# A transformer layer on eight cores: the first batch's maxima added by matmuls with a one-hot tile, later weight loads, all weight scaling on ScalarE, and new orders

## The chip, the cores and the metric

The kernel runs on the eight cores of one Trainium2 chip. Each core works on its own four of 32 batches, with no exchange between cores, and all execute the same program. A core has five engines with a queue each: TensorE (matrix products into PSUM), VectorE, ScalarE and GpSimd (element-wise work), and SyncE, which only issues DMAs. ScalarE's queue issues some DMAs too. The metric is the time on the device of the slowest core, in us.

## The reference

Per batch of 256 tokens with 128 features: multi-head attention with 16 heads of 8 features, keys and values out of a shared projection, and a rotary part of 32 features that all heads share; a layer norm; a mixture of eight experts of which two are picked per token, beside a shared expert; a second layer norm.

```python
c_kv = x @ W_kv_down
k_rope = rotary(c_kv @ W_k_rope); q_rope = rotary(x @ W_q_rope)
k, v, q = heads(c_kv @ W_k_up), heads(c_kv @ W_v_up), heads(x @ W_q)
scores = (q k^T + q_rope k_rope^T) / sqrt(8 + 32), causal
x = layernorm(x + softmax(scores) v @ W_o)
h = gelu(x Wu[e]);  y[e] = h Wd[e]          # 8 experts and the shared one
x = layernorm(x + shared + sum of the two picked y[e] with their weights)
```

## The kernel before

Every product is made of three half-precision products (high times high, high times low, low times high), so most operands exist as a high and a low part; the steps named `..._lo` and `split_...` make the low parts by a subtraction.

Each engine executes a list of steps that is written out by hand (`PE_ORDER`, `ACT_ORDER`, `DVE_ORDER` for VectorE, `POOL_ORDER` for GpSimd, `SP_ORDER` for SyncE). An entry is `step:batch:part`, in TensorE's list with `@` and the PSUM bank (of seven) that it fills. An engine goes through its list strictly in order, waits at each step for semaphores, and TensorE also waits until the earlier contents of the bank have been read. So a late step holds everything that is behind it in its list.

For each batch the attention goes so:

- `down_project`, `project_qk`, `project_rope`, `project_v` on TensorE. VectorE's `rotate` and an `add_rope` make the rotary rows; `round_rope` and `split_rope` write their high and low part into `rope_rows`.
- `stacks` holds, for each head, 122 rows whose product over the partitions is a score: 96 rotary rows, equal for all heads, which `spread_rope` copies in (for batches 2 and 3 only for four heads, and a DMA, `spread_rows`, copies them on to the other twelve); 24 rows of the head's own q and k, brought by the DMAs of `stack_heads`; two rows for the maxima.
- `max_group` (twelve in a batch) makes causal scores in one layout, and VectorE's `reduce_max` takes the negative maximum of each row. `transpose_max` turns the maxima by a product with the identity, ScalarE's `copy_max` and VectorE's `split_max` write their high and low part into `max_rows`, and the DMAs of `stack_max` put these as rows 120 and 121 into `stacks`; a row of ones stands against them (`load_ones`). Batch 0 goes in two pieces of eight heads, the other batches in one.
- `score_group` (twelve in a batch, 256 columns for each of two heads or 128 for each of four) makes the scores in the other layout, out of 122 rows and so less the maximum. ScalarE's `exp_group` takes the exponential, GpSimd's `mask_group` masks, `values_step` multiplies by the values, `copy_av`, `transpose_av`, `normalise`, `transpose_attn` and `project_out` finish.

Then come, for each batch, a norm, the router, and nine experts with `up`, `gelu` (ScalarE), `split_hidden` (VectorE or GpSimd), `down` and `add_expert` (VectorE). The expert weights come in six loads (`load_wide`, 384 KB each); each is scaled (`wide_scale`, three on GpSimd and three on ScalarE), rounded (`wide_hi`, ScalarE) and split (`wide_lo`, five on GpSimd and one on VectorE). `load_tokens` brings the tokens again for the first sum.

The code of `score_group` has a second way already, for the batches that `MAX_DIRECT` lists (none here): 120 rows of `stacks`, and a second matmul onto the same bank that adds a head's maxima out of `max_rows`, with a one-hot column of `selector` as its weights. The prologue on GpSimd fills `selector` although nothing reads it here.

## Time and profile before

| | us |
|---|---|
| median of three runs | 142.34 (142.34 to 142.54) |
| profiled execution | 142.53 |
| span of its slowest core, first to last instruction | 140.5 |
| busy: TensorE, ScalarE, VectorE, GpSimd | 117.7, 105.0, 99.1, 89.4 |
| mean granted clock of TensorE on that core | 0.959 |

The profile is of one execution, on its slowest core; the other seven have spans of 137.0 to 140.4. Between the span and the time lie 2.0 us that no instruction fills. Busy times are of the whole span. Matmuls are pipelined, so a busy TensorE is not one at its peak. A granted clock of 1 stands for 2.4 GHz, one of 0.5 for 1.2 GHz.

### The profile page before, as it was taken

To read this page: it belongs to the slowest core of one execution; us is meant where nothing else is said; L and a number is where in the kernel's file an instruction comes from. 1 tells how busy PE (TensorE), PEld (TensorE's weight loads), DVE (VectorE), ACT (ScalarE), POOL (GpSimd) and SP (SyncE) were. 2 spreads that over 40 slices of the span, in tenths; PEclk is the share of its full clock that TensorE was granted. 3 is DMA by queue.
4 is the path that set the end of the run, shared out by engine and by line. 5 is a ranking of instruction groups with operands and counts; after the bars stand their busy time and mean duration, and the time that the engine had idled before them with its cause. 6 is when DMAs were issued, how large, how long until landed. Compare 5 with 4: busy or idle time off the path is not lost.

```text
span 140.5 us, 3941 instructions; the slowest of 8 cores (137.0 to 140.5 us)
## 1 busy us (share of the span) xinstructions
PE 117.7 (84%) x1480; PEld 91.4 (65%) x1480; DVE 99.1 (71%) x274; ACT 105.0 (75%) x210; POOL 89.4 (64%) x162
## 2 busy tenths in 40 slices
PE   7868848560899969989999999999999999999900
PEld 5446625430566647647656767999699999999900
DVE  0488999995398877786342424899998787748850
ACT  4356769991358398987999999991899966999122
POOL 7895213000694569999998975475498848466732
PEclk9999999997579999999999999999999999999985
DMA  5704558985999791000000000000001000100011
GB/s 120 207 26 71 66 69 90 94 157 139 222 224 337 230 226 45 15 0 0 5 5 0 5 2 5 0 0 5 2 5 37 0 5 0 42 0 0 5 40 37
DMA packets 6004, 8.90 MB, mean 63 GB/s; under 512 B 674, under 2 KB 4514, under 8 KB 5986
## 3 DMA queue, kind: packets, MB, share of 16 engines
q1 hardware_dynamic: 5338, 7.87, 25.9%
q10 hardware_dynamic: 648, 0.79, 3.1%
q8 instruction: 12, 0.20, 0.6%
q14 instruction: 6, 0.05, 0.1%
HBM read 4.13 MB, written 0.52 MB: 33 GB/s over the span
## 4 chain that ended last, share of the span: by engine, by line
PE 35%; POOL 22%; DVE 18%; issue 13%; DMA 7%; ACT 2%; ACTq 1%; POOLq 0%; DVEq 0%
PE banks L620 25%; DMA wide_in<-w_up 7%; DVE xT_in L1159 7%; POOL probs L977 5%; PE avbank L745 5%; POOL wide_lo L422 5%; POOL wide_in L1022 5%; PE banks L722 3%; DVE neg_max L1067 2%; POOL v_pad L964 2%; PE banks L754 1%; DVE hid_lo L449 1%; DVE stacks L501 1%; DVE rope_products L1061 1%; POOL rstd L999 1%
## 5 line engine op out<-in xcount | busy, mean ns | idle before, releaser
L1067 DVE TENSOR_REDUCE neg_max<-banks 128x2 f32<-128x512 f32 (+1 forms) x48 | 30.4, 682 | 7.7 <-PE banks L689 7.6
L449 POOL TENSOR_TENSOR hid_lo<-wide_in,hid_hi 128x512 f16<-128x512 f32 x19 | 22.3, 1182 | 12.4 <-ACT wide_in L927 12.3
L880 ACT ACTIVATE probs<-banks 128x512 f32<-128x512 f32 x48 | 24.9, 603 | 6.9 <-PE banks L722 6.9
L926 ACT ACTIVATE hid_hi<-banks 128x512 f16<-128x512 f32 x36 | 24.0, 666 | 3.4 <-PE banks L620 3.3
L977 POOL TENSOR_SCALAR_AFFINE_SELECT probs<-probs 128x256 f32<-128x256 f32 (+1 forms) x48 | 22.8, 504 | 5.2 <-ACT probs L880 5.0
L620 PE MATMUL banks<-wide_hi,hid_lo 128*128 128x128 f16 x144 | 24.8, 219 | 0.0
L620 PE MATMUL banks<-wide_lo,hid_hi 128*128 128x128 f16 x144 | 24.8, 219 | 0.0
L620 PE MATMUL banks<-wide_hi,hid_hi 128*128 128x128 f16 x144 | 24.8, 219 | 0.0
L927 ACT ACTIVATE wide_in<-banks 128x512 f32<-128x512 f32 x36 | 24.3, 675 | 0.0
L1159 DVE SCALAR_TENSOR_TENSOR xT_in<-banks,gates,xT_in 128x128 f32<-128x128 f32 x64 | 19.6, 345 | 6.0 <-PE banks L620 3.9
L620 PE MATMUL banks<-x1T_hi,wide_hi 128*128 128x256 f16 x72 | 19.7, 273 | 0.0
L620 PE MATMUL banks<-x1T_hi,wide_lo 128*128 128x256 f16 x72 | 19.6, 273 | 0.0
L620 PE MATMUL banks<-x1T_lo,wide_hi 128*128 128x256 f16 x72 | 19.6, 273 | 0.0
L685 PE MATMUL banks<-causal,ident_bf 128*128 128x256 bf16 (+1 forms) x48 | 15.9, 331 | 4.0 <-DMA stacks<-qk 1.4
L689 PE MATMUL banks<-stacks 120*128 120x128 f16 (+1 forms) x128 | 18.6, 257 | 0.0
L722 PE MATMUL banks<-stacks 122*128 122x128 f16 (+1 forms) x128 | 13.6, 250 | 5.1 <-DMA stacks<-max_rows 5.1
L449 DVE TENSOR_TENSOR hid_lo<-wide_in,hid_hi 128x512 f16<-128x512 f32 x17 | 12.8, 761 | 4.7 <-ACT wide_in L927 4.6
L745 PE MATMUL avbank<-probs,v_pad 128*32 128x256 f32 (+1 forms) x256 | 15.1, 334 | 0.9 <-POOL probs L977 0.8
L722 PEld LDWEIGHTS banks<-stacks 122*128 122x128 f16 x128 | 9.9, 98 | 8.3 <-issue 7.0
L1022 POOL TENSOR_SCALAR wide_in<-wide_in 128x768 f32<-128x768 f32 x3 | 6.4, 2137 | 12.3 <-DMA wide_in<-w_up 12.3
L620 PEld LDWEIGHTS banks<-wide_hi,hid_hi 128*128 128x128 f16 x144 | 14.1, 98 | 0.1
L620 PEld LDWEIGHTS banks<-wide_lo,hid_hi 128*128 128x128 f16 x144 | 14.1, 98 | 0.1
(138 smaller groups left out, 262.2 us busy)
## 6 DMA issues: line engine op xcount, KB each, us to landing
stacks<-stacks SPq DMA_DIRECT2D x2, 1152.0 KB, 11.5
stacks<-qk SPq DMA_DIRECT2D x19, 64.0 KB
wide_in<-w_down SPq DMA_DIRECT2D x3, 384.0 KB, 15.2
wide_in<-w_up SPq DMA_DIRECT2D x2, 384.0 KB, 11.1
xT_in<-x_turned SPq DMA_DIRECT2D x4, 128.0 KB, 4.5
xT_in<-x SPq DMA_DIRECT2D x1, 512.0 KB, 12.9
wide_in<-w_up ACTq DMA_DIRECT2D x1, 384.0 KB, 10.3
out<-xT_in SPq DMA_DIRECT2D x3, 128.0 KB, 1.7
```

Of the source, the lines that this page charges most:

```text
L449: engine.tensor_tensor(hid[LO][:, e, :], hid_full[:, e, :], hid[HI][:, e, :], ALU.subtract).then_inc(semaphores["split_hidden"], 1)
L620: mm = pe.matmul(to, stationary[a], moving[b], start=start and j == 0, stop=stop and j == 2)
L685: pe.matmul(scores[:, :, t * P:keys], ident_bf[:, :], causal[:, :].unsqueeze(1).to_broadcast([P, nh, P]), start=True, stop=False, skip_gro ...
L689: mm = pe.matmul(scores[:, a, :], q[:, h0 + a, t * P:keys], k[:, h0 + a, 0:keys], start=False, stop=(a == nh - 1), skip_group_check=True)
L722: mm = pe.matmul(to, k[:, h, kt * P:(kt + 1) * P], q[:, h, kt * P:T], start=True, stop=n not in MAX_DIRECT)
L745: mm = pe.matmul(avbank[32 * j:32 * j + 32, part, cols], v_pad[:, n % V_BUFS, kt, h, :], p_cols, start=(s == 0), stop=(s == N_AV - 1), ski ...
L880: act.activation(probs[:, g, :], bank_of["score_group", n, g], ACT.Exp, scale=SCORE_SCALE).then_inc(act_exp, 1)
L926: act.activation(hid[HI][:, e, :], of, ACT.Gelu, scale=UNSCALE)
L927: act.activation(hid_full[:, e, :], of, ACT.Gelu, scale=UNSCALE).then_inc(act_gelu, 1)
L977: pool.affine_select(out=block_of, in_=block_of, compare_op=ALU.is_ge, fill=0.0, base=0, pattern=[[0, heads], [1, P]], channel_multiplier= ...
L1067: dve.tensor_reduce(maxima(n)[:, t, piece, first:first + nh], bank_of["max_group", n, g].rearrange("p (h k) -> p h k", h=nh), AX_X, ALU.ma ...
L1159: dve.scalar_tensor_tensor(tokens[:, n, t, :], of[:, t * D:(t + 1) * D], gates[:, n, t, e - 1:e], tokens[:, n, t, :], ALU.mult, ALU.add).t ...
```

## The change

Batch 0 takes the second way of `score_group`: its maxima are added by 32 matmuls, and its four DMAs of `stack_max` go. `selector` becomes a tile in which each head's one-hot column is laid out over 128 columns; a step `make_selector` in GpSimd's list fills it, instead of the prologue. `rope_rows` has two buffers for four batches in turn, so `round_rope` of batch n waits until the spreads of batch n - 2 are done. All six `wide_scale` are on ScalarE and all six `wide_lo` on GpSimd. All four `round_rope` are on ScalarE; most of the spreads go from ScalarE to VectorE, `add_rope:0` and `split_x:1` from GpSimd to VectorE, `copy_xT:3` from ScalarE to GpSimd, `place_values:0` from ScalarE to VectorE. The loads of weights stand later in the queues' lists than `stack_heads`, and `load_tokens` behind all of them. Every list is in a new order. The lists are cut here to their first parts (new ones only) and SyncE's list.

```diff
-MAX_DIRECT = []
+MAX_DIRECT = [0]
...
 PE_ORDER = """
     down_project:0:0@0 keep_warm:0:0 project_rope:0:0@6 project_qk:0:0@1 down_project:1:0@5 project_v:0:0@2
+    down_project:2:0@4 project_v:1:0@3 project_rope:1:0@0 project_qk:1:0@6 down_project:3:0@2 keep_warm:0:1
+    project_qk:2:0@5 project_v:2:0@1 project_rope:2:0@3 project_rope:3:0@0 project_qk:3:0@4 max_group:0:0@6
+    max_group:0:1@2 max_group:0:2@5 max_group:0:3@3 max_group:0:4@6 max_group:0:5@2 max_group:0:6@5
+    max_group:0:7@3 max_group:0:8@6 transpose_max:0:0@2 project_v:3:0@1 score_group:0:0@4 score_group:0:1@0
+    score_group:0:2@2 score_group:0:3@5 score_group:0:4@3 score_group:0:5@6 max_group:0:9@4 max_group:0:10@4
+    max_group:0:11@0 max_group:1:0@2 values_step:0:0 max_group:1:1@5 max_group:1:2@4 max_group:1:3@3
+    values_step:0:1 values_step:0:2 max_group:1:4@6 values_step:0:3 transpose_max:0:1@0 max_group:1:5@2
+    max_group:1:6@5 max_group:1:7@4 max_group:1:8@3 max_group:1:9@6 max_group:1:10@2 max_group:1:11@0
+    score_group:0:6@5 score_group:0:7@4 score_group:0:8@3 max_group:2:0@5 max_group:2:1@6 max_group:2:2@2
+    score_group:0:9@4 transpose_max:1:0@0 values_step:0:4 score_group:0:10@5 score_group:0:11@3 max_group:2:3@6
+    max_group:2:4@4 max_group:2:5@0 max_group:2:6@5 values_step:0:5 values_step:0:6 max_group:2:7@2
+    max_group:2:8@3 max_group:2:9@6 max_group:2:10@4 values_step:0:7 max_group:2:11@0 max_group:3:0@5
+    max_group:3:1@2 max_group:3:2@1 score_group:1:0@3 score_group:1:1@6 score_group:1:2@4 transpose_max:2:0@0
+    transpose_av:0:0@3 score_group:1:3@5 score_group:1:4@6 score_group:1:5@4 score_group:1:6@2 values_step:1:0
...
 ACT_ORDER = """
     attn_hi:0:0 copy_xT:0:0 attn_hi:0:1 copy_ckv:0:0 copy_xT:1:0 attn_hi:0:2 copy_xT:2:0 copy_hi_qk:0:0
+    copy_ckv:1:0 round_rope:0:0 copy_ckv:2:0 place_values:1:0 stack_heads:0:3 copy_hi_qk:1:0 copy_ckv:3:0
+    stack_heads:1:2 round_rope:1:0 copy_hi_qk:2:0 stack_heads:1:1 spread_rope:1:1 copy_hi_qk:3:0
+    place_values:2:0 stack_heads:3:0 copy_max:0:0 stack_heads:3:3 exp_group:0:0 round_rope:2:0 exp_group:0:1
+    exp_group:0:2 exp_group:0:3 exp_group:0:4 exp_group:0:5 load_wide:0:3 round_rope:3:0 wide_scale:0:0
+    copy_max:0:1 wide_hi:0:0 wide_scale:0:1 wide_hi:0:1 exp_group:0:6 wide_scale:0:2 exp_group:0:7 wide_hi:0:2
+    exp_group:0:8 exp_group:0:9 copy_max:1:0 wide_scale:0:3 exp_group:0:10 wide_hi:0:3 exp_group:0:11
+    wide_scale:0:4 wide_hi:0:4 wide_scale:0:5 place_values:3:0 wide_hi:0:5 copy_av:0:0 exp_group:1:0
...
 DVE_ORDER = """
+    attn_lo:0:0 split_x:0:0 attn_lo:0:1 split_ckv:0:0 split_x:1:0 rotate:0:0 attn_lo:0:2 add_rope:0:0
+    split_x:2:0 place_values:0:0 split_ckv:1:0 split_qk:0:0 split_rope:0:0 rotate:1:0 split_ckv:2:0
+    spread_rope:0:0 spread_rope:0:2 split_qk:1:0 split_ckv:3:0 spread_rope:0:1 split_rope:1:0 split_qk:2:0
+    rotate:2:0 reduce_max:0:0 reduce_max:0:1 reduce_max:0:2 reduce_max:0:3 reduce_max:0:4 reduce_max:0:5
+    split_qk:3:0 rotate:3:0 split_max:0:0 reduce_max:0:6 reduce_max:0:7 reduce_max:0:8 spread_rope:0:3
+    spread_rope:1:0 reduce_max:0:9 split_rope:2:0 reduce_max:0:10 spread_rope:2:0 reduce_max:0:11 reduce_max:1:0
+    reduce_max:1:1 reduce_max:1:2 reduce_max:1:3 reduce_max:1:4 reduce_max:1:5 split_max:0:1 reduce_max:1:6
+    reduce_max:1:7 reduce_max:1:8 reduce_max:1:9 reduce_max:1:10 reduce_max:1:11 reduce_max:2:0 reduce_max:2:1
+    split_rope:3:0 split_max:1:0 spread_rope:3:0 reduce_max:2:2 reduce_max:2:3 reduce_max:2:4 reduce_max:2:5
...
 POOL_ORDER = """
+    clear_values:0:0 clear_values:1:0 make_selector:0:0 copy_xT:3:0 repeat_qk:0:0 split_x:3:0 clear_values:2:0
+    add_rope:1:0 repeat_qk:1:0 repeat_qk:2:0 add_rope:2:0 repeat_qk:3:0 mask_group:0:0 mask_group:0:1
+    mask_group:0:2 add_rope:3:0 mask_group:0:3 mask_group:0:4 mask_group:0:5 wide_lo:0:0 wide_lo:0:1
+    mask_group:0:6 mask_group:0:7 wide_lo:0:2 mask_group:0:8 mask_group:0:9 mask_group:0:10 wide_lo:0:3
+    mask_group:0:11 wide_lo:0:4 wide_lo:0:5 mask_group:1:0 mask_group:1:1 mask_group:1:2 mask_group:1:3
...
 SP_ORDER = """
-    stack_heads:0:0 stack_heads:0:1 stack_heads:0:3 stack_heads:1:0 stack_heads:1:3 stack_heads:1:1
-    stack_heads:2:1 load_ones:0:0 stack_heads:2:0 load_tokens:0:0 stack_heads:3:2 stack_max:0:0 load_wide:0:0
-    stack_heads:3:0 stack_heads:3:1 stack_heads:3:3 stack_max:0:1 spread_rows:2:0 load_wide:0:2 load_wide:0:3
-    load_wide:0:4 load_wide:0:5 stack_max:1:0 spread_rows:3:0 stack_max:2:0 stack_max:3:0 store:0:0 store:1:0
-    store:2:0 store:3:0 store:3:1
+    stack_heads:0:0 stack_heads:0:2 stack_heads:0:1 stack_heads:1:0 stack_heads:1:3 stack_heads:2:0
+    stack_heads:2:2 stack_heads:2:3 stack_heads:2:1 load_ones:0:0 stack_heads:3:2 stack_heads:3:1 load_wide:0:0
+    load_wide:0:1 load_wide:0:2 spread_rows:2:0 load_wide:0:4 load_wide:0:5 load_tokens:0:0 stack_max:1:0
+    spread_rows:3:0 stack_max:2:0 stack_max:3:0 store:0:0 store:1:0 store:2:0 store:3:0 store:3:1
...
-        rope_rows = sb("rope_rows", [ROPE_ROWS, NB, 2, T], F16)
+        rope_rows = sb("rope_rows", [ROPE_ROWS, 2, 2, T], F16)
...
-        selector = sb("selector", [LO_ROWS + NH, NH], F16)
+        selector = sb("selector", [LO_ROWS + NH // 2, NH // 2, P], F16)
...
             def round_rope(n, j):
                 engine.wait_ge(*made["add_rope", n, 0])
-                rows = rope_rows[:, n]
+                if n >= 2:
+                    spread_done(engine, n - 2)
+                rows = rope_rows[:, n % 2]
...
                     if g == 0:
-                        pe.wait_ge(pool_consts, 9)
+                        pe.wait_ge(pool_selector, 3)
...
                     if n in MAX_DIRECT:
-                        chosen = selector[0:LO_ROWS + in_piece, h % in_piece:h % in_piece + 1]
-                        mm = pe.matmul(to, chosen.to_broadcast([LO_ROWS + in_piece, P]),
-                                       max_rows[0:LO_ROWS + in_piece, at, kt * P:T], start=False, stop=True)
+                        mm = pe.matmul(to, selector[0:LO_ROWS + in_piece, h % in_piece, :], max_rows[0:LO_ROWS + in_piece, at, kt * P:T], start=False, stop=True)
...
-            pool.memset(selector[:, :], 0.0).then_inc(pool_consts, 1)
-            pool.wait_ge(pool_consts, 7)
-            for part, row in enumerate([0, LO_ROWS]):
-                pool.affine_select(out=selector[:, :], in_=selector[:, :], compare_op=ALU.not_equal, fill=1.0, base=-row,
-                                   pattern=[[-1, NH]], channel_multiplier=1).then_inc(pool_consts, 1)
-                pool.wait_ge(pool_consts, 8 + part)
+            pool.wait_ge(pool_consts, 6)
+
+            def make_selector(n, j):
+                pool.memset(selector[:, :, :], 0.0).then_inc(pool_selector, 1)
+                for part, row in enumerate([0, LO_ROWS]):
+                    pool.wait_ge(pool_selector, 1 + part)
+                    pool.affine_select(out=selector[:, :, :], in_=selector[:, :, :], compare_op=ALU.not_equal, fill=1.0,
+                                       base=-row, pattern=[[-1, NH // 2], [0, P]], channel_multiplier=1
+                                       ).then_inc(pool_selector, 1)
```

## Rows read from the trace of the kernel before

**Rows 1.** Waits of TensorE: engine, line, releaser; us in total, times, longest us.

```profile
PE banks L722 <- DMA stacks<-max_rows: 5.1, 1, 5.1
```

**Rows 2.** Timeline of TensorE, 35 to 56 us: start us, us, instruction [idle before].

```profile
35.72 1.01 PE L722 MATMUL banks<-stacks 122*128 122x256 f16 x4 [5.14 <-DMA stacks<-max_rows]
...
40.53 0.60 PE L722 MATMUL banks<-stacks 122*128 122x256 f16 x4
...
40.96 0.27 PE L685 MATMUL banks<-causal,ident_bf 128*128 128x256 bf16 x1
...
43.08 0.61 PE L722 MATMUL banks<-stacks 122*128 122x128 f16 x8
...
43.52 0.38 PE L697 MATMUL banks<-ident,neg_max 128*16 128x128 f32 x2
...
55.56 0.62 PE L754 MATMUL banks<-ident,av_sb 128*128 128x128 f32 x4
```

**Rows 3.** Busy time by stage: window, length, busy us (instructions), clock, DMA share, GB/s.

```profile
25.50:30.50 5.00, 3.34 (x30) 1.95 (x28) 4.94 (x10) 5.00 (x4) 0.00 (x0) 1.00 0.94 122
30.50:36.00 5.50, 0.36 (x3) 0.25 (x3) 3.02 (x6) 1.75 (x1) 0.00 (x0) 0.76 0.61 163
36.00:40.20 4.20, 4.20 (x24) 2.84 (x23) 2.63 (x4) 1.92 (x3) 3.68 (x5) 0.50 1.03 211
40.20:52.00 11.80, 10.20 (x119) 6.63 (x120) 9.82 (x18) 8.46 (x17) 7.00 (x11) 1.00 0.94 263
58.00:133.60 75.60, 74.59 (x1025) 62.29 (x1024) 52.83 (x180) 64.75 (x142) 57.19 (x96) 1.00 0.02 6
```

**Rows 4.** Groups by line and shape: busy us, mean ns | idle before.

```profile
L722 PEld LDWEIGHTS banks<-stacks 122*128 122x128 f16 x128 | 9.9, 98 | 8.3 <-issue 7.0 <-ACT probs L880 0.4
...
L501 ACT COPY stacks<-rope_rows 96x4096 f16<-96x4096 f16 x2 | 7.1, 3594 | 0.0
...
L1022 POOL TENSOR_SCALAR wide_in<-wide_in 128x768 f32<-128x768 f32 x3 | 6.4, 2137 | 12.3 <-DMA wide_in<-w_up 12.3
...
L467 ACT ACTIVATE wide_in<-wide_in 128x768 f32<-128x768 f32 x3 | 2.6, 851 | 2.2 <-DMA wide_in<-w_up 2.2
...
L857 ACT CAST wide_hi<-wide_in 128x768 f16<-128x768 f32 x6 | 4.8, 834 | 2.1 <-POOL wide_in L1022 2.1
...
L977 POOL TENSOR_SCALAR_AFFINE_SELECT probs<-probs 128x512 f32<-128x512 f32 x16 | 9.8, 631 | 5.0 <-ACT probs L880 5.0
```

**Rows 5.** Timeline of VectorE, 11 to 46 us.

```profile
11.34 1.27 DVE L484 CAST rope_rows<-rope_sum 64x256 f16<-64x256 f32 x3
...
12.65 0.71 DVE L442 TENSOR_TENSOR rope_rows<-rope_sum,rope_rows 32x256 f16<-32x256 f32 x1
...
16.67 0.68 DVE L501 COPY stacks<-rope_rows 96x2048 f16<-96x2048 f16 x1
...
17.27 3.67 DVE L1067 TENSOR_REDUCE neg_max<-banks 128x4 f32<-128x512 f32 x6
...
21.90 0.42 DVE L442 TENSOR_TENSOR rope_rows<-rope_sum,rope_rows 32x256 f16<-32x256 f32 x1
...
44.85 0.41 DVE L1031 SCALAR_TENSOR_TENSOR max_rows<-banks,max_rows 16x256 f16<-16x256 f32 x1
```

**Rows 6.** DMA issues: KB each, median us from issue to landing.

```profile
stacks<-stacks SPq DMA_DIRECT2D x2, 1152.0 KB, 11.5
...
wide_in<-w_down SPq DMA_DIRECT2D x3, 384.0 KB, 15.2
...
xT_in<-x SPq DMA_DIRECT2D x1, 512.0 KB, 12.9
```

**Rows 7.** Timeline of ScalarE and its DMA queue, 17 to 56 us.

```profile
17.22 1.59 ACTq L535 DMA_DIRECT2D stacks<-qk  x1
...
54.43 0.51 ACT L937 ACTIVATE v_pad<-banks 128x96 f32<-128x96 f32 x3 [0.33 <-PE avbank L745]
...
54.81 0.61 ACT L887 COPY av_sb<-avbank 128x512 f32<-128x512 f32 x1
```

159 lines of the change are left out of this document (62 added, 97 removed).

## The prediction

> **What bounds the kernel now.** I read four views in this order: the waits, the busy times by stage, the timelines of the engines around the longest wait, and the DMA issues.
>
> The waits show one entry of 5.1 us: TensorE (L722, the first score group) waits for a DMA that copies the first batch's maxima into `stacks` [rows 1]. In the timeline that first score group starts at 35.72 [rows 2]. The stages show what it costs: from 30.5 to 36 TensorE is busy for 0.36 of 5.5 us, and from 36 to 40.2 its granted clock is 0.50, the 1.2 GHz level, after that idle time. From 58 to 133.6 it is busy for 74.59 of 75.6 us [rows 3]. So the end is set by TensorE's queue: what is not idle before 58 us comes off the end, and nothing else does. VectorE is the engine beside it that matters: 4.94 of 5 us busy in 25.5 to 30.5, the time in which the first maxima are found [rows 3].
>
> As a meeting point of both orders I take `transpose_av:0`, at 55.56 before [rows 2]. In both orders TensorE has then done the same products, but for one score group more in the new one (0.22 us) and the extra matmuls. The gain is 55.56 minus the new start, plus 0.2, carried unchanged through the full stretch behind it.
>
> **The change, part by part.** *The direct maxima.* They take four small DMAs of batch 0 off SP and add 32 matmuls, 16 over 256 columns and 16 over 128. Four score matmuls of 256 columns occupy 0.43 us (40.53 to the next start at 40.96), eight of 128 columns 0.44 us (43.08 to 43.52) [rows 2], with one weight load each. So 16 x 0.108 + 16 x 0.055 = 2.6 us. The bound above is a selector load that is fully exposed, 98 ns each [rows 4]: 2.6 + 3.1 = 5.7 us. I take 2.6, since the neighbouring rows have the same alternation. A selector load targets rows of the array that the running matmul uses. The Trainium skill, TensorE: Matmul & The Clock Gate, section The mechanism, says that loads overlap running matmuls only when their row groups differ; by that the term is an estimated 5.7 us. The trace disagrees: with loads of 98 ns the 128-column matmuls follow each other after 55 ns. The cover for the 2.6 us: between the first score group and the meeting point TensorE has 2.1 (4.2 us at half clock) + 10.2 + about 3.5 = 15.8 us of work [rows 3], plus eight maximum groups that now come later (three or four times 0.108 each, together 2.9) and the 2.6, so 21.3 us, in a stretch that comes out at 26 us below. Without that cover they cost 2.6.
>
> *VectorE up to the first maxima.* Its first reduction starts at 17.27 before [rows 5]. Ahead of it now also stand a spread of four heads (0.60, from 16.67 to 17.27), `rotate:2` (taken as long), `split_rope:1` (2 x 0.42) and four steps of about 0.42 (`split_x:1`, `add_rope:0`, `place_values:0`, `split_ckv:3`): 3.7 us. `round_rope:0` leaves it (1.27), and `split_rope:0` should take 0.42 a piece for 0.71, when GpSimd is not copying beside it: 0.6 [rows 4, 5]. Net +1.9 us, of which idle time ahead takes some 0.7: I take 18.5, between 17.3 and 19.2. Six reductions of 0.61 end at 22.2 [rows 5]. `split_qk:3` and `rotate:3` follow (1.4), then `split_max:0:0` (0.4). ScalarE must have made `copy_max:0:0` by then; it has six DMA issues and a 3.6 us spread [rows 4] ahead of it, and I reckon 23.9 if an issue holds it 0.7. So the split ends at 24.3 and the first score group starts there instead of at 35.72.
>
> *VectorE as the next bound.* 11.4 us are not gained: VectorE becomes what is late. From 24.3 to `reduce_max:2:2` it has 21 reductions (12.8 us), the spreads 0:3, 1:0 (eight heads, taken as two), 2:0 and 3:0 (3.05 at 0.60 and a little), `split_rope` 2 and 3 (1.7) and two `split_max` (0.8): 18.4 us, so 42.7. `split_max:1:0` ends at 41.5, against 44.85 + 0.41 before [rows 5]. The same spreads leave ScalarE, where the double one took 3.6 us [rows 4].
>
> *The spread by DMA.* `max_group:2:3` waits for `spread_rows:2:0`. It can be issued at 30.7, behind `spread_rope:2:0`, and with the 11.5 us of its row lands at 42.2 [rows 6]; I allow 42.9, and with the group itself (0.44) VectorE, there at 42.7, waits 0.6. Nine more reductions end at 48.8, and with them TensorE reaches `transpose_av:0` at 49.2.
>
> *Weight loads and tokens later, all scaling on ScalarE.* GpSimd loses three scalings of 2.14, ScalarE gets them at 0.85 [rows 4]. GpSimd has idle time there and nothing waits for it, so the gain is nil; ScalarE is where it costs, because exponentials queue behind. `load_wide` 4 and 5 are issued behind the spread, at about 31.4 and 32. With the 15.2 us of the last weight loads before [rows 6] they land at 46.6 and 47.2. By bytes: spread, three loads and the tokens are 1152 + 3 x 384 + 512 KB = 2.9 MB [rows 6], which at the 263 GB/s of 40.2 to 52 takes 11 us, at the 122 GB/s of 25.5 to 30.5 23.6 us [rows 3]: 41.7 to 54.3. I take 46, near the row, because as much is outstanding as there, less the second spread. Behind it on ScalarE stand `wide_scale:4`, `wide_hi:4`, `wide_scale:5`, `wide_hi:5` (2 x 0.85 + 2 x 0.83), then `place_values:3` and `copy_av:0` (1.0 together, 54.43 to 55.42 [rows 7]): 4.4 us, so `copy_av:0` ends at 50.4 instead of letting TensorE go at 49.2. Queued behind it are the exponentials of batch 1, and behind those TensorE's banks. This part costs 1.2 us.
>
> *The rest.* `make_selector` is about 3.5 us of GpSimd (two selects over 1024 columns, twice those of a mask of 0.63 [rows 4], and a memset taken at 0.95), in front of `copy_xT:3`, whose batch TensorE needs only after its third projection; the two short selects of the old prologue go. Two buffers for `rope_rows` make `round_rope:2` wait for `spread_rope:0:3`: ScalarE stands still for about 1 us at 25.7 to 26.8 with four exponentials behind it, while VectorE is still the later one. SP issues `load_tokens` last; the tokens are used first by `residual:0`, behind the whole of batch 0's attention. `wide_lo` is now all on GpSimd, covered by the scalings that left. All of these I cost at nothing; uncovered they would be 1 us each at most.
>
> **The sum.** New meeting point 50.4; gain 55.56 - 50.4 + 0.2 = 5.4 us. The profiled execution took 142.53 (span 140.5 and 2.0 around it), 0.2 above the median of 142.34. 142.5 - 5.4 = 137.1. A difference under 0.2% is about what a measurement of this kernel can't tell from no change.
>
> **The rivals.** *A, the loads stay hidden.* They land by 44.8, which the rate of 263 GB/s allows, and ScalarE never waits: meeting point 49.2 or a little less, time 135.9; with no wait of any kind TensorE would get there at 24.3 + 21.3 = 45.6 and the time would be 132.4. Against it stands the 15.2 of the row. *B, the front is later.* VectorE is full, so each us by which the first split is later costs one. One issue stood 1.59 us on ScalarE's queue [rows 7]; at that price six cost 5 us more than I reckoned, at the middle of 0.7 and 1.59 2.5 us more: 139.6. The same comes from VectorE beside GpSimd: 0.71 for 0.42 [rows 5], on eight of the moved spreads and splits, is 2.3 us: 139.4. The Trainium skill, SBUF — State Buffer, section Who interferes with whom, has a rule for it: copies in a two-port mode, and operations with two SBUF inputs, exclude GpSimd's reads for a whole instruction, and the later one waits. By that rule moving spreads and `add_rope:0` to VectorE is bad where GpSimd masks; the trace agrees on the split at 12.65, and does not say which of the two engines would lose. *C, slower: the loads are far too late.* At 122 GB/s they land at 54.3, `copy_av:0` ends at 58.7, and the time is 142.5 + 3.1 - 0.2 = 145.4. It decides from a landing at 51.4 on. For it: the weights are issued in one heap with the spread, and ScalarE now executes every scaling in the middle of its exponentials. Against: the heap is as large as that of before. *D, nothing changes*: the wait on the DMA becomes one of the same size on VectorE, which was full before and is full after; the 11.4 us would have to be lost, and my walk loses 6.
>
> **Chances.** Forecast (135.8 to 138.6) 0.45, A 0.20, B 0.20, C 0.11, D 0.04. The likeliest gives 137.1. The range reaches into A down to 134 and over B up to 141. Faster by over 0.2% is the forecast with A and nearly all of B, 0.84; slower is C and a tail of B, 0.12; the same 0.04.
>
> **What would show it.** Right: no wait on `stacks<-max_rows` at L722 before 45 us; first score group near 24.3; clock 1.00 through 30 to 40 us; VectorE near full from 20 to 49; `copy_av:0` near 50 with ScalarE waiting for `wide_in` just ahead; TensorE full from there; everything after some 5 us earlier. Wrong: a first score group after 27 (B), ScalarE waiting for `wide_in` beyond 50 (C) or not at all (A), or new idle time of TensorE behind the meeting point, which I took as unchanged at 1 us of 75.6.

## The result: 152.37 us, slower by 6.5%, and the profile after

The median is 152.37 us (151.33 to 153.68, four runs) beside 142.44 us before (142.34 to 143.56, four runs): a ratio of 1.0654, with a 95% interval of 1.0566 to 1.0742. The ratio sets the mean of three of these runs against the mean of the four before and leaves out the one of 153.68 us, in which the cores of one die ran slower than those of the other. The forecast was 137.1 and the range ended at 141. The profiled execution took 151.33 us with a span of 149.5 on its slowest core, core 1.

The wait that was to go has gone: TensorE waits for no `stacks<-max_rows` ahead of the first score group, and that group starts at 25.93 instead of 35.72 [rows 1, 2]. From the timeline of TensorE after:

```profile
25.93 0.27 PE L723 MATMUL banks<-stacks 120*128 120x256 f16 x1 [0.95 <-issue]
26.13 0.28 PE L726 MATMUL banks<-max_rows,selector 40*128 40x256 f16 x1
26.34 0.28 PE L723 MATMUL banks<-stacks 120*128 120x256 f16 x1
...
27.68 0.39 PE L723 MATMUL banks<-stacks 120*128 120x256 f16 x1
28.00 0.39 PE L726 MATMUL banks<-max_rows,selector 40*128 40x256 f16 x1
...
55.84 0.23 PE L723 MATMUL banks<-stacks 120*128 120x128 f16 x1
56.00 0.23 PE L726 MATMUL banks<-max_rows,selector 40*128 40x128 f16 x1
...
66.78 0.66 PE L753 MATMUL banks<-ident,av_sb 128*128 128x128 f32 x4
```

What counts here is the distance from start to start. At full clock it is 0.21 us over 256 columns and 0.16 over 128, where score matmuls before took 0.108 and 0.055 [rows 2]; from 27.7 on, at half clock, it is 0.33 over 256. The meeting point `transpose_av:0` is at 66.78 instead of 55.56. The stages, in the columns of [rows 3]:

```profile
25.90:27.40 1.50, 1.47 (x7) 0.66 (x7) 1.50 (x3) 0.53 (x1) 0.00 (x0) 1.00 0.71 81
27.40:33.80 6.40, 6.40 (x26) 2.57 (x25) 2.23 (x3) 3.45 (x8) 1.22 (x3) 0.51 1.11 122
33.80:40.00 6.20, 5.42 (x31) 2.92 (x31) 4.36 (x8) 1.81 (x4) 2.71 (x4) 0.50 1.02 137
40.00:47.70 7.70, 5.81 (x61) 3.50 (x59) 4.23 (x8) 2.23 (x4) 0.32 (x1) 0.92 1.04 250
47.70:57.50 9.80, 9.71 (x48) 4.26 (x48) 6.72 (x13) 6.24 (x11) 6.09 (x7) 0.65 0.50 119
66.80:142.00 75.20, 75.20 (x1045) 64.65 (x1045) 54.67 (x183) 64.08 (x141) 56.23 (x98) 1.00 0.02 6
```

The idle stretch of 30.5 to 36 has become a busy one at a clock of 0.5, and VectorE, forecast to be near full there, is busy for 2.23 of 6.4 us and waits 5.25 us for TensorE. From the meeting point on TensorE is full, as before. The second place is on ScalarE and in the transfers. The waits of ScalarE and VectorE (us in total, times, longest):

```profile
ACT wide_in L466 <- DMA wide_in<-w_up: 6.8, 1, 6.8
...
DVE max_rows L1033 <- ACT max_rows L873: 4.7, 4, 2.4
```

The timeline of ScalarE, and the DMA issues with their median time to landing, which answer to [rows 6, 7]:

```profile
45.47 0.84 ACT L466 ACTIVATE wide_in<-wide_in 128x768 f32<-128x768 f32 x1 [6.81 <-DMA wide_in<-w_up]
46.22 0.34 ACT L873 CAST max_rows<-banks 8x256 f16<-8x256 f32 x1
...
65.56 0.61 ACT L886 COPY av_sb<-avbank 128x512 f32<-128x512 f32 x1
```

```profile
stacks<-stacks SPq DMA_DIRECT2D x2, 1152.0 KB, 12.2
wide_in<-w_up SPq DMA_DIRECT2D x3, 384.0 KB, 20.3
```

ScalarE's list has `wide_scale:0:0` ahead of `copy_max:0:1`. The load of w_up that it needs was issued at 26.13 and landed 19.3 us later, so the second half of the first batch's maxima stood behind a transfer of weights. The chain of work that ended last runs through it:

```profile
26.13 19.32 DMA wide_in<-w_up
```

VectorE's timeline has the ends of that, beside the 44.85 of [rows 5]:

```profile
20.45 3.67 DVE L1069 TENSOR_REDUCE neg_max<-banks 128x4 f32<-128x512 f32 x6
...
34.88 0.69 DVE L1069 TENSOR_REDUCE neg_max<-banks 128x4 f32<-128x512 f32 x1 [5.25 <-PE banks L690]
...
46.60 0.41 DVE L1033 SCALAR_TENSOR_TENSOR max_rows<-banks,max_rows 8x256 f16<-8x256 f32 x1 [2.44 <-ACT max_rows L873]
...
55.93 0.41 DVE L1033 SCALAR_TENSOR_TENSOR max_rows<-banks,max_rows 16x256 f16<-16x256 f32 x1 [1.04 <-ACT max_rows L873]
```

### The profile page after: what moved, and what is told of

It reads as the page before. It is cut to its first block, busy times and chain, and to the rows that moved or that the text cites. A ratio compares the mean times of both kernels' runs of the same rounds, so it can differ in the third digit from the quotient of the medians.

```text
span 149.5 us, 4004 instructions; the slowest of 8 cores (143.3 to 149.5 us)
## 1 busy us (share of the span) xinstructions
PE 134.2 (90%) x1512; PEld 98.2 (66%) x1512; DVE 102.3 (68%) x274; ACT 100.8 (67%) x211; POOL 89.2 (60%) x161
## 4 chain that ended last, share of the span: by engine, by line
PE 61%; DVE 15%; DMA 15%; issue 4%; POOL 1%; ACT 1%; SPq 1%; POOLq 0%; DVEq 0%
PE banks L621 30%; DMA wide_in<-w_up 13%; PE banks L723 8%; PE avbank L744 8%; PE banks L690 5%; DVE xT_in L1161 4%; PE banks L686 3%; DVE neg_max L1069 3%; PE banks L726 3%; DMA wa_in<-w_attn 2%; DVE qk L1033 2%; DVE stacks L502 1%; PE banks L753 1%; DVE ckvT_lo L1033 1%; PE banks L656 1%
## 5 line engine op out<-in xcount | busy, mean ns | idle before, releaser
L1069 DVE TENSOR_REDUCE neg_max<-banks 128x2 f32<-128x512 f32 (+1 forms) x48 | 30.5, 684 | 12.6 <-PE banks L690 12.5
L879 ACT ACTIVATE probs<-banks 128x512 f32<-128x512 f32 x48 | 25.9, 612 | 9.1 <-PE banks L726 7.2
L448 POOL TENSOR_TENSOR hid_lo<-wide_in,hid_hi 128x512 f16<-128x512 f32 x21 | 26.3, 1271 | 5.5 <-ACT wide_in L926 5.4
L925 ACT ACTIVATE hid_hi<-banks 128x512 f16<-128x512 f32 x36 | 26.1, 724 | 3.6 <-PE banks L621 3.6
L926 ACT ACTIVATE wide_in<-banks 128x512 f32<-128x512 f32 x36 | 26.4, 734 | 0.0
L1161 DVE SCALAR_TENSOR_TENSOR xT_in<-banks,gates,xT_in 128x128 f32<-128x128 f32 x64 | 19.3, 342 | 3.4 <-PE banks L621 1.6
L723 PE MATMUL banks<-stacks 122*128 122x256 f16 (+3 forms) x128 | 20.2, 262 | 1.2 <-issue 0.9
L690 PE MATMUL banks<-stacks 120*128 120x128 f16 (+1 forms) x128 | 21.2, 281 | 0.0
L686 PE MATMUL banks<-causal,ident_bf 128*128 128x256 bf16 (+1 forms) x48 | 17.5, 364 | 3.2 <-DVE max_rows L1033 1.8
L421 POOL TENSOR_TENSOR wide_lo<-wide_in,wide_hi 128x768 f16<-128x768 f32 x6 | 9.8, 1641 | 11.7 <-ACT wide_hi L856 11.6
L723 PEld LDWEIGHTS banks<-stacks 122*128 122x128 f16 (+1 forms) x128 | 10.7, 99 | 8.5 <-issue 4.7
L690 PEld LDWEIGHTS banks<-stacks 120*128 120x128 f16 x128 | 13.2, 113 | 4.3 <-issue 1.6
## 6 DMA issues: line engine op xcount, KB each, us to landing
wide_in<-w_down ACTq DMA_DIRECT2D x1, 384.0 KB, 12.6
```

The source lines that it names most:

```text
L448: engine.tensor_tensor(hid[LO][:, e, :], hid_full[:, e, :], hid[HI][:, e, :], ALU.subtract).then_inc(semaphores["split_hidden"], 1)
L686: pe.matmul(scores[:, :, t * P:keys], ident_bf[:, :], causal[:, :].unsqueeze(1).to_broadcast([P, nh, P]), start=True, stop=False, skip_gro ...
L690: mm = pe.matmul(scores[:, a, :], q[:, h0 + a, t * P:keys], k[:, h0 + a, 0:keys], start=False, stop=(a == nh - 1), skip_group_check=True)
L723: mm = pe.matmul(to, k[:, h, kt * P:(kt + 1) * P], q[:, h, kt * P:T], start=True, stop=n not in MAX_DIRECT)
L879: act.activation(probs[:, g, :], bank_of["score_group", n, g], ACT.Exp, scale=SCORE_SCALE).then_inc(act_exp, 1)
L925: act.activation(hid[HI][:, e, :], of, ACT.Gelu, scale=UNSCALE)
```

## The experiments

The theories, in which the height of a matmul is the number of rows of its operands (120 for the stack matmul of a head, 40 for its selector matmul). *Theory 1*: the direct groups are dear, because a 40-row matmul beside a 120-row one exposes every weight load, and because TensorE falls to half clock while it works on them. *Rival 1*: the loss is ScalarE's wait for weights. *Rival 2*: the new orders are slower in themselves. *Theory 3* came up on the way: the weights' transfers, issued in a heap ahead of smaller ones, hold up whatever lands behind them. In the edits, which are cut to what matters, `...` stands for what is left out.

All medians and, from the trace of each kernel's slowest core, the start of the first score group, of `copy_av:0` and `copy_av:1`, and of TensorE's last instruction (each start is of one execution, and the cores differ by some us):

| kernel | us | ratio to before (95%) | score | copy_av:0 | copy_av:1 | TensorE's last |
|---|---|---|---|---|---|---|
| before | 142.4 | | 35.7 | 54.8 | 68.9 | 133.5 |
| after | 152.4 | 1.057 to 1.074 | 25.9 | 65.6 | 78.9 | 142.0 |
| e1 equal heights | 146.9 | 1.024 to 1.035 | 25.9 | 61.3 | 74.6 | 137.7 |
| e2 no direct | 157.0 | 1.091 to 1.106 | 42.1 | 70.3 | 84.2 | 147.3 |
| e3 old orders, direct | 155.3 | 1.078 to 1.094 | 34.5 | 69.5 | 82.6 | 146.8 |
| e4 late scaling | 154.1 | 1.072 to 1.092 | 27.1 | 62.7 | 81.2 | 144.3 |
| e5 grouped | 148.2 | 1.030 to 1.048 | 26.7 | 62.3 | 75.6 | 138.7 |
| e6 = e1 + e4 | 153.9 | 1.071 to 1.087 | 25.7 | 63.0 | 81.6 | 144.7 |
| e7 = e3, equal heights | 145.5 | 1.014 to 1.029 | 34.3 | 57.9 | 71.9 | 136.4 |
| e10 loads behind the spread | 150.5 | 1.045 to 1.062 | 25.5 | 52.4 | 77.5 | 141.8 |
| e11 = e7, selector later | 144.7 | 1.006 to 1.020 | 34.3 | 56.7 | 70.8 | 135.2 |
| e12 transfers in order | 146.2 | 1.022 to 1.034 | 26.7 | 48.7 | 72.0 | 136.5 |
| e13 = e12, 40 rows | 155.6 | 1.089 to 1.100 | 27.3 | 59.8 | 80.8 | 146.0 |
| e14 before, loads in a heap | 147.0 | 1.029 to 1.042 | 36.9 | 60.3 | 73.3 | 137.7 |
| e18 split loads | 146.7 | 1.021 to 1.036 | 26.1 | 53.8 | 70.5 | 137.6 |
| e19 low parts on VectorE | 143.8 | 1.006 to 1.018 | 25.6 | 54.0 | 69.6 | 134.2 |

### Heights of the two matmuls

```diff
-max_rows = sb("max_rows", [LO_ROWS + NH, ...   selector = sb("selector", [LO_ROWS + NH // 2, ...
+max_rows = sb("max_rows", [MAX_ROWS, ...       selector = sb("selector", [MAX_ROWS, ...
-mm = pe.matmul(to, selector[0:LO_ROWS + in_piece, h % in_piece, :], max_rows[0:LO_ROWS + in_piece, at, kt * P:T], ...
+mm = pe.matmul(to, selector[:, h % in_piece, :], max_rows[:, at, kt * P:T], ...
```

> The changed kernel with one edit: selector and max_rows lie on all 120 rows of the stacks (rows without a one or a maximum are zero), so that both matmuls of a head have 120 rows; the values are the same. Theory 1 (the 40-row matmul beside the 120-row matmul exposes each weight load, and TensorE then falls to half clock while it is busy with them): the spacing of the 256-column matmuls falls from 0.213 us to about 0.11 us, that of 128 columns from 0.16 to about 0.055, the first six direct groups take under 4 us instead of 7.9, and the time falls by 5 to 10 us, to 142 to 147 us. Rival 1 (the weight loads and the scaling on ScalarE are the loss): within 1.5 us of the changed kernel, 150 to 153. Rival 2 (two matmuls on one output region with different operand tensors are slow whatever their height): spacing stays 0.2 us and the time 150 to 153.

Measured: 146.88 us. TensorE's timeline:

```profile
25.91 0.27 PE L723 MATMUL banks<-stacks 120*128 120x256 f16 x1 [0.95 <-issue]
26.02 0.27 PE L726 MATMUL banks<-max_rows,selector 120*128 120x256 f16 x1
...
27.66 0.22 PE L723 MATMUL banks<-stacks 120*128 120x128 f16 x1
27.71 0.22 PE L726 MATMUL banks<-max_rows,selector 120*128 120x128 f16 x1
```

The distances are 0.11 and 0.055 us, and the first six groups take 2.6 us (25.91 to 28.55) instead of 7.9. The weight loads show the difference directly, first in the changed kernel and then in e1:

```profile
26.12 0.09 PEld L726 LDWEIGHTS banks<-max_rows,selector 40*128 40x128 f16 x1
26.34 0.10 PEld L723 LDWEIGHTS banks<-stacks 120*128 120x128 f16 x1
```

```profile
25.91 0.10 PEld L726 LDWEIGHTS banks<-max_rows,selector 120*128 120x128 f16 x1
26.02 0.10 PEld L723 LDWEIGHTS banks<-stacks 120*128 120x128 f16 x1
```

With 40 rows a load starts 0.01 us ahead of its own matmul (26.13 and 26.34); with 120 it starts with the matmul before (25.91 for the one at 26.02). Theory 1 holds for the loads. What the first six groups gave back was spent elsewhere, as stages and waits show:

```profile
27.40:33.80 6.40, 5.44 (x71) 3.73 (x69) 6.31 (x11) 4.97 (x11) 3.57 (x7) 1.00 1.10 120
33.80:40.00 6.20, 3.55 (x46) 2.27 (x35) 2.96 (x5) 0.00 (x0) 0.21 (x1) 1.00 1.10 133
40.00:47.70 7.70, 0.01 (x1) 0.01 (x1) 0.45 (x2) 1.60 (x3) 0.00 (x0) 0.51 1.03 248
```

```profile
ACT wide_in L466 <- DMA wide_in<-w_up: 12.6, 1, 12.6
...
PE banks L686 <- DVE max_rows L1033: 10.3, 1, 10.3
```

ScalarE's wait for weights grew from 6.8 to 12.6 us, and TensorE now stands still for 10.3 us behind it. The second maxima, `split_max:0:1`, come at 47.2 us, no earlier than the 46.6 of the changed kernel, so what reached the end came from the second six groups. Rival 1 is real too, beside the first loss and not only behind it.

Two heights in between, `selector[0:104]` and `selector[0:72]` with `max_rows` likewise (one run each, so no interval):

> The changed kernel with a selector matmul of 104 rows beside the stack matmul of 120 (the added rows are zero). If equal height is what hides the weight load: spacing stays 0.16 to 0.21 us. If it is enough that both reach into the same last 32 rows: 0.11 us at 256 columns and 0.055 us at 128, as with 120 rows; time as with 120 rows, 145 to 148 us.

> The changed kernel with a selector matmul of 72 rows beside the stack matmul of 120. If what counts is that both reach into the same last 32 rows: 72 rows are slow as 40 are, 0.21 us at 256 columns and 0.16 at 128, TensorE at half clock, 150 to 153 us. If only a small operand is slow: 0.11 and 0.055 us, 145 to 148 us.

Measured: 146.66 and 147.47 us. Both are within 0.6 us of 120 rows. So it is not equality that counts (104), nor the same last 32 rows (72): of the heights tried only 40 is slow. The kernel with 72 rows:

```profile
27.61 0.27 PE L723 MATMUL banks<-stacks 120*128 120x256 f16 x1 [0.95 <-issue]
27.72 0.27 PE L726 MATMUL banks<-max_rows,selector 72*128 72x256 f16 x1
...
29.39 0.22 PE L723 MATMUL banks<-stacks 120*128 120x128 f16 x1
29.45 0.22 PE L726 MATMUL banks<-max_rows,selector 72*128 72x128 f16 x1
```

Then the order within a group, with the 40 rows kept (told in words here):

```diff
-for each head: stack matmul, selector matmul
+for each head: stack matmul (the first with start=True); then for each head: selector matmul
```

> The changed kernel with its 40-row selector; only the order within a direct score group is changed: first the stack matmuls of all its heads (120 rows), then the selector matmuls of all its heads (40 rows). Theory 1 in its narrow form (a weight load is exposed where the height changes from one matmul to the next): within a group the matmuls start 0.11 us apart at 256 columns and 0.055 us at 128, and only the two changes of height in each group cost some 0.1 us; first six groups in 3 to 4 us, time like that of equal heights, 146 to 148 us. Rival (a 40-row weight load is always exposed, whatever stands ahead of it): the stack matmuls 0.11 us apart, the selector matmuls still 0.16 to 0.21; 148 to 151 us.

Measured: 148.16 us. On the core shown TensorE is at full clock in the first six groups, and `x4` counts matmuls in a row:

```profile
28.94 0.39 PE L728 MATMUL banks<-max_rows,selector 40*128 40x256 f16 x2
29.26 0.40 PE L723 MATMUL banks<-stacks 120*128 120x128 f16 x4
29.59 0.39 PE L728 MATMUL banks<-max_rows,selector 40*128 40x128 f16 x4
```

Four matmuls take 0.33 us, that is 4 x 0.055 and 0.11 once. So 40 rows behind 40 rows cost nothing more; the load is exposed where 40 and 120 follow each other, in either direction. That is the narrow form of theory 1. Why TensorE does not load ahead across this change of height no run shows; the 0.105 us that it costs over 256 and over 128 columns alike is near the 0.1 us of a load. The Trainium skill, TensorE: Matmul & The Clock Gate, section The mechanism, has loads overlap only when the row groups differ. These runs disagree twice: loads onto the same rows are hidden at 72, 104 and 120 rows beside 120, and at 40 beside 40.

### The clock

The granted clock from 28 to 34 us over all cores: with 40 rows in turn it is 0.50 to 0.79 on all eight (after) and 0.54 to 0.77 on all eight (e13); with 72, 104 or 120 rows it is 1.00 on all eight in e1, e8, e9 and e12; grouped, 1.00 on three and 0.50 to 0.63 on five. The stretch on the slowest core, e13 first and then e12, which differs by the height alone:

```profile
28.00:34.00 6.00, 6.00 (x24) 2.31 (x23) 3.04 (x4) 3.66 (x8) 1.23 (x3) 0.55 0.59 82
```

```profile
28.00:34.00 6.00, 5.04 (x61) 3.51 (x62) 5.91 (x10) 4.67 (x11) 3.16 (x6) 1.00 0.59 79
```

So in these two the lower clock comes with the heights in turn. Busy time does not explain it: a lower clock stretches the same work, and in e5 TensorE is busy for the same 5.21 of 6.00 us on three cores at 0.50 and on three at 1.00. Nor are the heights enough by themselves. In e3 (40 rows in turn, below) core 0 and core 7 differ, in this order:

```profile
44.00:62.00 18.00, 18.00 (x176) 10.86 (x176) 11.54 (x22) 12.34 (x25) 11.67 (x15) 1.00 0.42 132
44.00:62.00 18.00, 18.00 (x89) 7.68 (x85) 5.16 (x9) 6.59 (x12) 6.54 (x11) 0.50 0.59 173
```

Their spans are 142.3 and 153.7 us. In the changed kernel, too, the clock stays at 1.00 from 46 to 58 us on cores 0, 2, 4 and 7, while cores 1 and 5 have 0.65 and 0.66 from 47.7 to 57.5; the spans are 143.3 to 143.8 us on the four and 149.5 and 149.3 on the two. Before its fall (25.9 to 27.4 in the changed kernel) the clock was at 1.00 and TensorE in the direct groups already. What decides between the two levels stays open.

### The direct form in the old orders

```diff
-MAX_DIRECT = []                      # the kernel before, with its own lists
+MAX_DIRECT = [0]                     # laid-out selector, two buffers of rope_rows, no stack_max:0:*
+clear_values:1:0 make_selector:0:0 clear_values:2:0 ...        (GpSimd's list)
```

> The kernel before, in its own orders and with its own weight loads, with direct maxima for the first batch alone: laid-out selector (two buffers of rope_rows make room for it), no stacked maxima for that batch. Theory 1: the 5.1 us wait on the stacks goes, but the direct matmuls start 0.21 us apart and pull the clock to half; 143 to 150 us, slower than before by 1 us or more. Rivals 1 and 2 (the direct matmuls are cheap, what was lost came from the weights and the orders): 137 to 141 us, faster than before.

> The kernel before in its own orders, direct maxima for the first batch with both matmuls on 120 rows. Against the same with 40 rows (155.3 us): Theory 1 says that the direct groups cost 5.2 us of TensorE instead of 11.9, that the clock does not stay at half, and that the time falls to 139 to 143 us. If it is the missing wait itself (TensorE busy without a pause) that brings the clock down, it stays at 148 us or more.

Measured: 155.25 us with 40 rows, 145.52 with 120. The heights, with the clock that falls with them, are worth 9.7 us here. Rivals 1 and 2, as the whole of the loss, fall with e3: without new orders and without moved weights the direct form lost 13 us. The time of 40 rows was beyond the expected 150; its slowest core (153.7) was at half clock from 44 to 62 us, its fastest (142.3) at 1.00 from 28 us on. With 120 rows the eight cores span 138.7 to 143.3 us, so on the core that kept the full clock the exposed loads hardly show at the end. The time of e7 was above the expected 143; TensorE waited 3.7 us for GpSimd, where `make_selector` stood ahead of `split_x:1:0`.

```diff
-clear_values:1:0 make_selector:0:0 clear_values:2:0 split_x:1:0 ...
+... repeat_qk:3:0 make_selector:0:0 wide_scale:0:0 ...
```

> The kernel before in its own orders with direct maxima on 120 rows, as in the run of 145.5 us, but GpSimd builds the selector in its idle stretch behind the last repeat_qk instead of ahead of split_x:1:0, where TensorE waited 3.7 us for GpSimd. If that wait was what the direct form lost in the old order: 139 to 143 us, at or under the kernel before. If the loss sits elsewhere (weights scaled late on GpSimd, masks): 144 us or more.

Measured: 144.65 us. The wait went, 0.9 us came back, and the direct form was still not faster than before. The first score group starts 1.4 us earlier only, and `copy_av:0` not earlier at all. So in the old orders the 5.1 us wait hid behind other work. On the core shown TensorE waits 3.2 us at 30.0 for a transfer of the heads' q and k rows, for which it waited 1.4 before; what else takes the gain was not followed.

### Weights and transfers

```diff
-round_rope:3:0 wide_scale:0:0 copy_max:0:1 wide_hi:0:0 wide_scale:0:1 ... exp_group:0:11        (ScalarE's list)
+round_rope:3:0 copy_max:0:1 ... exp_group:0:11 wide_scale:0:0 wide_hi:0:0 wide_scale:0:1 ...    (wide_lo likewise on GpSimd)
```

> The changed kernel with the scaling and rounding of the wide weights moved on ScalarE from between the exponentials of the first batch to behind them and into the second batch, and their low parts on GpSimd likewise. Rival 1 (ScalarE's 6.8 us wait for the late load is the loss): the second maxima (split_max:0:1) come 5 us or more earlier than 46.6 us and the time falls by 4 to 7 us, to 145 to 148. Theory 1: the second maxima come earlier too, but the direct groups keep their 0.21 us spacing and half clock, and the time falls by 0 to 3 us, to 149 to 152.

> The changed kernel with both edits: 120 rows for both matmuls, and the scaling of the wide weights moved behind the first batch's exponentials. Theory 1 with rival 1 as a second loss behind it (the time that equal heights gave back in the first half was spent again in a 12.6 us wait of ScalarE for the load of weights): the wait goes, the second half of the first batch runs by 42 us instead of 55, and the time is 136 to 141 us, at or under the kernel before. If the two losses hide each other no further, or the late weights hold the second batch: 142 to 147.

Measured: 154.14 and 153.91 us. Both expectations missed: ScalarE's wait for weights went (e4) or fell to 1.4 us (e6), and the time did not fall. In e6 it rose by 7.0 us over e1; the 1.8 us of e4 over the changed kernel lie within the two intervals. In e6 the chain of waits shows what took its place:

```profile
32.40 22.87 DMA stacks<-stacks
```

The spread of the third batch's rotary rows, issued behind three loads of weights, took 22.9 us to land, against a median of 11.5 in [rows 6], and TensorE waited 11.6 us for it. With the loads issued behind the spread (and ScalarE's load three steps later, the scaling further into the second batch):

```diff
-load_wide:0:0 load_wide:0:1 load_wide:0:2 spread_rows:2:0 load_wide:0:4 ...     (SP's list)
+spread_rows:2:0 load_wide:0:0 load_wide:0:1 load_wide:0:2 load_wide:0:4 ...
```

> The kernel with 120 rows and the late scaling, and the weights' transfers moved too: on SP's queue the three loads of w_up stand behind the spread of the third batch's rotary rows instead of ahead of it, ScalarE's load goes out three steps later, and the scaling stands between the second batch's exponentials. Theory 3 (the heap of weight transfers issued at 26 us shares the DMA engines with the spread, which took 22.9 us to land instead of some 11): the spread issued at 32.4 us lands by 45 us, TensorE's 11.6 us wait for it goes or falls under 2 us, and the time falls from 153.9 to 139 to 145 us. If the DMA engines were full without the weights: the spread still takes 18 us or more and the time stays at 150 or more.

Measured: 150.49 us. The spread landed after 13.6 us, and `copy_av:0` came at 52.4, but the next small transfer was then late. From TensorE's timeline:

```profile
45.92 0.38 PE L686 MATMUL banks<-causal,ident_bf 128*128 128x512 bf16 x1 [3.18 <-DMA stacks<-stacks]
...
57.09 1.44 PE L723 MATMUL banks<-stacks 122*128 122x256 f16 x6 [3.68 <-issue]
```

The second batch's scores start at 57.09, though its stacked maxima were issued by 44.1, behind five loads and the tokens. The profile names no releaser for that start; VectorE was done with all maximum groups ahead of it by 55.33, so the transfer is the condition that is left. The spread came nearly as expected (45.8 us for 45, a wait of 3.2 for under 2), the time did not. Theory 3 without any direct matmul, in the kernel before:

```diff
-stack_max:0:0 load_wide:0:0 stack_heads:3:0 ... spread_rows:2:0 load_wide:0:2 load_wide:0:3 ...
+stack_max:0:0 load_wide:0:0 load_wide:0:2 load_wide:0:3 stack_heads:3:0 ... spread_rows:2:0 ...
```

> The kernel before with one edit on SP's queue: the two loads of weights that follow the spread of the third batch's rotary rows are issued together with the first load, ahead of the fourth batch's stack_heads. No direct matmuls. Theory 3: they share the DMA engines with the stacked maxima and the spread, which land later; copy_av:0:0 comes 3 to 8 us later than 54.8 us, and the time is 145 to 150 us. If loads are hidden whenever they are issued: 141.5 to 143.5 us.

Measured: 147.04 us, as theory 3 said. TensorE's timeline:

```profile
36.89 1.01 PE L722 MATMUL banks<-stacks 122*128 122x256 f16 x4 [4.78 <-DMA stacks<-max_rows]
...
50.96 0.59 PE L685 MATMUL banks<-causal,ident_bf 128*128 128x512 bf16 x1 [2.95 <-DMA stacks<-stacks]
```

The first wait is as before; the second, of 2.95 us, was 0.3 in the kernel before. The Trainium skill, DMA: Bandwidth & Descriptors, section Issuing engines are not separate DMA queues, says that transfers of all issuing engines run on the same 16 engines and interleave. In e6 the spread, issued at 32.4 us, landed at 55.3, and the two loads issued right behind it landed at about 57, which agrees; whether small transfers would be spared on another engine's queue no run here tests.

Then all small transfers first (with ScalarE's load and the scaling later once more), and its twin with 40 rows:

```diff
-spread_rows:2:0 load_wide:0:0 ... load_tokens:0:0 stack_max:1:0 spread_rows:3:0 ...
+spread_rows:2:0 stack_max:1:0 spread_rows:3:0 load_wide:0:0 ... load_tokens:0:0 ...
```

> As the run of 150.5 us (120 rows, late scaling, loads behind the third batch's spread), but all five of SP's loads of weights now stand behind the second batch's stacked maxima and the fourth batch's spread as well, ScalarE's load just ahead of copy_av:0:0, and the scaling two exponentials later. Theory 3 (the weights' transfers were ahead of whatever small transfer the first two batches wait for next): the third batch's spread lands within 10 us of 32 us, the second batch's stacked maxima within 3 us of their issue, copy_av:0:0 comes at 47 to 50 us as forecast and copy_av:1:0 some 14 us later instead of 25; TensorE ends 76 us behind copy_av:0:0, and the time is 133 to 139 us, under the kernel before. If the second batch is held by the scaling on ScalarE and the low parts on GpSimd and not by transfers: 144 us or more.

> The same with the changed kernel's own 40-row selector matmuls. Theory 1 with nothing left to hide it: the direct groups cost 11.9 us of TensorE instead of 5.2 and more at half clock, so that copy_av:0:0 and the time come 5 to 9 us later than with 120 rows. If the heights matter only where TensorE is the last to be ready: within 2 us of it.

Measured: 146.17 and 155.59 us. The heights are worth 9.4 us with the transfers out of the way, slightly over the upper end expected. With 120 rows `copy_av:0` came at 48.7, as expected, but `copy_av:1` 23.4 us behind it instead of 14. ScalarE's timeline in e12:

```profile
55.54 0.84 ACT L466 ACTIVATE wide_in<-wide_in 128x768 f32<-128x768 f32 x1 [1.46 <-DMA wide_in<-w_up]
56.42 0.83 ACT L856 CAST wide_hi<-wide_in 128x768 f16<-128x768 f32 x1
57.15 1.08 ACT L879 ACTIVATE probs<-banks 128x512 f32<-128x512 f32 x2
```

Six times 0.84 and 0.83, 10.0 us, stand between the exponentials of two batches that ScalarE bounds. Two loads early with their scaling in ScalarE's idle stretch, four later and further apart; then half of the scaling on GpSimd; then five low parts on VectorE:

```diff
+spread_rows:2:0 load_wide:0:0 load_wide:0:1 stack_max:1:0 spread_rows:3:0 load_wide:0:2 ...    (e15, e18: SP's list)
+wide_scale:0:0 wide_hi:0:0 place_values:3:0 wide_scale:0:1 wide_hi:0:1 copy_av:0:0 ...         (ScalarE's list)
+mask_group:1:9 wide_scale:0:3 mask_group:1:10 ...                                              (e16: GpSimd's list)
+reduce_max:3:3 wide_lo:0:1 reduce_max:3:4 reduce_max:3:5 split_attnT:0:0 wide_lo:0:2 ...       (e19: VectorE's list)
```

> As the run of 146.2 us, where copy_av:0:0 came at 48.7 us as forecast, but copy_av:1:0 23 us later, ScalarE scaling and rounding all six weights (1.7 us each) between the second batch's exponentials. Here two loads of weights go out right behind the third batch's spread, are scaled in ScalarE's idle stretch (44 to 50 us) ahead of copy_av:0:0, the other four in the second and third batch's exponentials, further apart. If ScalarE's 10 us of weights work, wherever it must stand between exponentials, is the second loss: copy_av:0:0 at 48 to 51, copy_av:1:0 14 to 17 us behind it instead of 23, and 138 to 142 us. If the two early loads hold up the spread and the stacked maxima again (theory 3): copy_av:0:0 at 52 us or later and 145 us or more.

> The same with three of the six scalings (2.1 us each there) given back to GpSimd, undoing the changed kernel's part of all scaling on ScalarE: GpSimd waited 25 us for exponentials in that run. If ScalarE between the exponentials is what bounds the second and third batch: another 1 to 3 us, 136 to 140 us. If GpSimd then holds its masks up: as the run with all scaling on ScalarE, or slower.

Measured: 151.08 and 158.16 us, but beside these two the kernel before itself took 144.5 to 148.5 us, so neither expectation is decided. In e16's trace `copy_av:2` came 12.3 us behind `copy_av:1`, in e15's 7.8 to 8.1; GpSimd had scalings of 2.1 us between its masks, and TensorE waited 6.1 us for masks instead of 2.7. That is a hint that GpSimd became the one that is waited for, and no more.

> The kernel with the loads split (two early, four late) and the scaling spread, measured once more, since no comparison came of the first measurement; its profile had copy_av:0:0 at 49 to 52 us and copy_av:1:0 16.7 us behind it, both as forecast. If these two landmarks decide: 138 to 143 us, 0.97 to 1.00 of the kernel before. If later steps cost more in the new orders: 144 us or more.

> The same with five of the six low parts of the weights on VectorE (0.95 us each in the kernel before) instead of GpSimd (1.61 us each), where they stand between the masks of the second and third batch and take 16% of the chain of waits from 45 to 95 us. If GpSimd's masks are what the second and third batch wait for: copy_av:2:0 comes some 3 us earlier and the time is 2 to 4 us less than with the low parts on GpSimd, 136 to 141 us, under the kernel before. If ScalarE bounds these batches: no change within 1 us.

Measured: 146.72 and 143.79 us. In e18 `copy_av:1` came 16.7 us behind `copy_av:0`, as expected, but on the slowest core `copy_av:0` came at 53.8 for 49 to 52: there TensorE waited 2.4 us for the third batch's spread, behind which the two early loads had been issued. That is the branch of theory 3 in e15's expectation. On the six cores where `copy_av:0` came by 51.5 the spans are 138.9 to 141.4 us, near the 137.0 to 140.5 of the kernel before. In e19 `copy_av:2` starts 6.7 us behind `copy_av:1` instead of 8.0, and the time is 2.9 us less: GpSimd's low parts (1.64 us each, 1.03 on VectorE) were on the path. It is the fastest version in the new orders, 8.6 us under the changed kernel, and it is still above the kernel before (1.006 to 1.018). Its slowest core (142.1 us) waits again for the spread:

```profile
PE banks L687 <- DMA stacks<-stacks: 3.1, 1, 3.1
```

The other seven span 137.5 to 139.9 us. No version was faster than the kernel before.

```diff
-load_wide:0:0 load_wide:0:1 load_wide:0:2 spread_rows:2:0 ...                                  (e2: the changed kernel)
+MAX_DIRECT = []; stack_max:0:0 load_wide:0:0 ... spread_rows:2:0 load_wide:0:4 load_wide:0:5 stack_max:0:1 load_tokens:0:0 ...
```

> The changed kernel with its orders and weight loads, but the first batch's maxima go through the stacked rows again: no direct matmuls, the two copies of maxima rows return to SP's queue (the first ahead of the first load of weights, the second behind the last). Theory 1 (direct matmuls at half clock are the loss): TensorE waits some 4 us for the first stack, but no stretch before 50 us is at half clock while TensorE is fully busy; 143 to 147 us. Rival 1 (scaling on ScalarE waits for late loads, with the first batch's second half behind it): stays at 149 to 153, with ScalarE still idle 6 us or more before wide_scale. Rival 2 (the new orders after 60 us are worse): also 149 to 153, with TensorE's fully busy stretch from 60 us on as long as in the changed kernel.

Measured: 157.03 us, outside all that was expected. TensorE's first score group waited 16.5 us, until 42.1, though the two DMAs of its maxima had been issued from 26.8 to 28.2, just ahead of the loads; whether they or the row of ones (issued at 23.3) landed last the trace does not tell. The run prices this placement of the stacked maxima and not the orders, so it tells nothing on rival 2.

## Why the prediction was wrong, point by point

- **The wait on the stacked maxima goes.** Right, and the first score group was at 25.9 for 24.3. VectorE's first reduction was at 20.45 for 18.5, outside 17.3 to 19.2. The mechanism was right and the front 1.6 us off.
- **The 2.6 us of 32 extra matmuls, with a bound of 5.7.** This step failed first. "The neighbouring rows have the same alternation" was not so: they alternate weights, but of equal height. With equal heights the term is right to the tenth (2.6 us for the first six groups with both matmuls, 25.91 to 28.55). With 40 beside 120 rows all 64 loads are exposed, the stack matmul's too, which the bound left out: 32 x 0.213 + 32 x 0.16 = 11.9 us against 5.2, so the term was 9.3 at full clock, and half clock came on top, which the prediction did not have at all. Both together cost 9.4 us (e13 against e12) and 9.7 (e7 against e3), of which the exposed loads at full clock are 6.7.
- **Cover for the 2.6 us, clock 1.00 from 30 to 40.** Wrong. The stretch was full and at 0.50, and VectorE waited 5.25 us for TensorE, where it was to be the next bound.
- **Weight loads.** The landing that was priced was that of loads 4 and 5 ahead of `copy_av:0`. The one that held was the first load, for `wide_scale:0:0` ahead of `copy_max:0:1`: 6.8 us, and 12.6 once TensorE was faster (e1) with TensorE at rest for 10.3 us behind it. The step that put this part at 1.2 us looked at one of two places where ScalarE's list meets a load.
- **The spread by DMA, 11.5 us to land.** Wrong as soon as nothing else was later: 22.9 us behind three loads (e6). The prediction counted the loads that are issued behind the spread; those that the new list issues ahead of it it left out.
- **The gain carried unchanged behind the meeting point.** Nearly right for this change: the meeting point came at 66.78, 16.4 us later than the forecast 50.4, and the profiled time 14.2 later (151.33 for 137.1), so the stretch behind it was 2.2 us shorter than was carried. It does not hold the other way: in e12 the first batch ended about as forecast, and the second took the weights' work on ScalarE, 23.4 us from `copy_av:0` to `copy_av:1` for the 13.3 of the changed kernel.
- **The rivals.** C, with 0.11, had the right kind for the second loss (scalings of late weights amid the exponentials), at another load. None had the heights; the rule of the Trainium skill spoke against the term, with a reason that the runs did not bear out, and was set aside because of rows of equal height.

What the runs leave. The first batch's delay is accounted for: `copy_av:0` comes at 65.6 us in the changed kernel, at 61.3 with equal heights alone (e1), at 59.8 with transfers and scaling moved alone (e13), and at 48.7 with both (e12). Up to the second maxima either loss alone is enough: they come at 46.6, 47.2, 45.6 and 37.6 us in these four. Of the time, equal heights give back 5.5 of 9.9 us at once. The moved transfers and scaling add 0.7 (e12 against e1), within the intervals, because the second batch then pays for the weights. Most of what came last, 2.9 us (e19 against e18), is the low parts' move to VectorE, where the kernel before had one of six; so it is not a loss of the change given back. 1.6 us (143.79 against 142.21 beside it) stay open. Whether the new orders are slower in themselves (rival 2) was not settled, but behind `copy_av:1` they need as long as the old (64.6 us in e19 and before), and in the profiled execution of e19 only the slowest core lies above the spans of the kernel before.

## What to carry to other kernels

A matmul added beside others is priced from rows with the same pair of shapes; when there are none, pad the smaller operand with zero rows to the height of its neighbour, or group the matmuls by height. Where a queue's list is reordered, ask of each transfer what is now ahead of it, and of each step that waits for a load what small step stands behind it. A gain at the front is worth its size only if the work that used the front's idle time has another place to go, as e12 shows. The slowest core is one of eight: its waits, beside those of the others, tell what is left.

## What the runs showed of the hardware that was not expected

- A weight load of about 0.1 us starts one matmul ahead beside a 120-row matmul when it has 72, 104 or 120 rows, and only with its own matmul when it has 40 (starts 0.11 against 0.21 us apart over 256 columns); 40 rows behind 40 are hidden again. The change is somewhere between 40 and 72.
- With 40 and 120 rows in turn TensorE's granted clock was 0.50 to 0.79 on all eight cores from 28 to 34 us, with equal heights 1.00 on all eight. A busy TensorE is no sign of either level: 18.00 of 18.00 us busy in e3 at 1.00 on one core and at 0.50 on another, from 44 to 62 us of the same program.
- The 1152 KB transfer from `stacks` to `stacks` landed after 22.9 us behind three loads of 384 KB (e6) and after 13.6 us ahead of them (e10).
